# Four graph layers in one kernel: layer-norm passes moved from GpSimd to VectorE, leaky rectifier as one ScalarE function, last product stored by row tiles, all queues re-ordered

## What was changed

- `norm` for all 16 pairs is on VectorE; a path on ScalarE (`shift`) is added and used by none. The semaphores of the normalisation steps are now one for all layers.
- The edge term `exp(leaky_relu(e))` was two `Exp` passes (slope 1 and slope 0.2) over each tile on ScalarE and a maximum on VectorE (`e_max`). It is now one `Prelu` pass on each tile and one `Exp` pass over both, all on ScalarE. The product `xw2_mm` loses two columns.
- The last step of each graph (`hid`, `x_out`, `store`) goes by row tiles of 128, and `hid_mm` takes two PSUM banks.
- The loads go in another order, the two parts of the first weight are waited for apart, and `DUE`, `FIRST_BANK` and `ON` are new throughout.
- Four filler matmuls are added ahead of `w_all_mm` of graph 3.

```diff
-HALF_STEPS = ("context", "c_inv", "inv_wide", "inv_mm", "inv_rows", "c_cols", "c_hi", "c_lo")
+HALF_STEPS = ("context", "c_inv", "inv_wide", "inv_mm", "inv_rows", "c_cols", "c_hi", "c_lo", "hid", "x_out", "store")
 DUE = {
-    "load_x": (0, 357, 714, 816), "load_w": (51, 459, 510, 204, 765, 918, 867, 306, 663), "load_qk": (102,),
-    "load_wv": (153,), "load_adj": (408, 612, 255, 561), "stats0": (306, 708, 1048, 1164),
...
+    "load_x": (0, 153, 357, 510), "load_w": (51, 255, 306, 459, 714, 765, 816, 867, 918), "load_qk": (102,),
+    "load_adj": (204, 408, 561, 612), "stats0": (306, 788, 1170, 1400), "moments0": (386, 868, 1337, 1622),
...
 ON = {
-    "norm0": "VPPP", "adj_t": "AAVA", "split_lo": "-PPPPPVPP", "norm1": "PPPP", "x1_bias": "VPPP",
-    "turned": "AAAAAAVVVVAAAVAAVAVVAAAAAAVAAAVA", "adj_hi": "PPAP", "adj_lo": "PPPP", "inv_rows": "VVVVAAVA",
-    "c_hi": "PPAAAPAA", "c_lo": "PPPVPPPP", "x2_bias": "PPPP", "norm2": "PPPV", "norm3": "PPVP", "xw1": "VVVA",
-    "alpha": "VVPV", "alpha_lo": "PPPV", "xw0": "VAAA", "y1_lo": "PVPV", "xw0_bias": "PVVP",
+    "norm0": "VVVV", "split_lo": "-PPPPPPVP", "adj_t": "VAAA", "norm1": "VVVV", "x1_bias": "VPPP", "adj_hi": "PPPP",
+    "adj_lo": "PPPV", "turned": "AVAAVAAAAAVVVAAAAAAVAAAAAAAAAAAA", "inv_rows": "AVVVVVAA", "c_hi": "PPPPPPAP",
+    "c_lo": "VPPPPPPP", "x2_bias": "PPPP", "norm2": "VVVV", "norm3": "VVVV", "xw1": "AAVA", "alpha": "PVPV",
+    "alpha_lo": "PPVV", "y1_lo": "VPPV", "xw0": "AAAA", "xw0_bias": "PVVP",
 }
 FILL = {
+    ("w_all_mm", 3): 4,
 }
...
                 if step == "store":
-                    sp.wait_ge(s_out, g + 1)
-                    sp.dma_start(out[g].rearrange("(t p) d -> p t d", p=P), x_even[:, g]).then_inc(s_stored, 16)
+                    r = n % NT
+                    sp.wait_ge(s_out, n + 1)
+                    sp.dma_start(out[g, r * P:(r + 1) * P], x_even[:, g, r]).then_inc(s_stored, 16)
...
                     for r in range(NT):
-                        nc.scalar.activation(spare[:, g, 0, r], whole("xw2_mm", g)[:, 0:N], ACT.Exp, bias=e_bias[:, g, r, 0:1])
-                        last = nc.scalar.activation(spare[:, g, 1, r], whole("xw2_mm", g)[:, 0:N], ACT.Exp,
-                                                    bias=e_bias[:, g, r, 1:2], scale=0.2)
+                        last = nc.scalar.activation(spare[:, g, 0, r], whole("xw2_mm", g)[:, 0:N], ACT.Prelu,
+                                                    bias=e_bias[:, g, r, 0:1], alpha=0.2)
                     last.then_inc(s_e, 1)
+                if step == "e_pow":
+                    act.wait_ge(s_e, g + 1)
+                    nc.scalar.activation(flat(spare[:, g, 0]), flat(spare[:, g, 0]), ACT.Exp).then_inc(s_e_pow, 1)
...
-                if step == "e_max":
-                    dve.wait_ge(s_e, g + 1)
-                    nc.vector.tensor_tensor(spare[:, g, 0], spare[:, g, 0], spare[:, g, 1], ALU.max).then_inc(s_e_max, 1)
...
                 if step == "hid":
-                    dve.wait_ge(s_hop_ps, g + 1)
+                    r = n % NT
+                    dve.wait_ge(s_hop_ps, n + 1)
                     hold(dve, "xw0_bias", g)
-                    scaled_add(spare[:, g, 1], banks("hid_mm", g, D), a_inv[:, g, 1], rows[:, g], s_hid)
+                    nc.vector.scalar_tensor_tensor(out=spare[:, g, 1, r], in0=banks("hid_mm", g, D)[:, r], scalar=a_inv[:, g, 1, r:r + 1],
+                                                   in1=rows[:, g, r], op0=ALU.mult, op1=ALU.add).then_inc(s_hid, 1)
```

More of the change, by code:

```diff
@@ new lines @@
+    "load_x": (0, 153, 357, 510), "load_w": (51, 255, 306, 459, 714, 765, 816, 867, 918), "load_qk": (102,),
[5 rows of a table added]
+    "rows_sb": (850,), "cols": (860,), "adj_turn": (1044, 1272, 1546, 1726),
+    "split_lo": (0, 1064, 1192, 1454, 1867, 1994, 2191, 2331, 2523), "vqk0": (1099, 1550, 2302, 2511),
+    "adj_t": (1110, 1373, 1612, 2172), "near_k_mm": (1182, 1593, 2486, 2576), "w_own": (1299, 1722, 2596, 2798),
+    "w_all_mm": (1525, 1814, 2666, 2850), "w_max": (1569, 1859, 2745, 3075), "w_exp": (1662, 1953, 2813, 3151),
@@ new lines @@
+    "wv_turn": (1683,), "wv_t": (1749,), "w_prob": (1825, 2121, 2896, 3450), "dots_mm": (1835,),
[7 rows of a table added]
+    "scores": (3405, 3406, 3407, 3408, 3500, 3843, 3844, 3845, 4641, 4642, 4643, 4644, 4965, 4966, 4967, 4990, 5960,
+        5961, 5962, 5964, 6100, 6242, 6243, 6244, 7269, 7270, 7271, 7272, 7364, 7452, 7467, 7495),
+    "masked": (3544, 3613, 3682, 3751, 4025, 4094, 4163, 4383, 4755, 4836, 4905, 4974, 5200, 5269, 5371, 5440, 6072,
+        6141, 6210, 6279, 6538, 6607, 6687, 6756, 7382, 7451, 7520, 7589, 7735, 8005, 8074, 8308),
@@ new lines @@
+    "neg": (3629, 3698, 3767, 3836, 4162, 4307, 4323, 4468, 4840, 4936, 4990, 5059, 5340, 5356, 5456, 5525, 6161,
+        6246, 6295, 6422, 6694, 6710, 6772, 6841, 7515, 7536, 7673, 7689, 7820, 8099, 8243, 8392),
+    "probs": (3662, 3760, 3858, 4029, 4225, 4493, 4591, 4716, 4911, 5057, 5155, 5375, 5594, 5692, 5790, 5888, 6194,
+        6292, 6390, 6536, 6731, 6829, 7073, 7171, 7548, 7646, 7744, 7842, 7940, 8233, 8331, 8478),
+    "adj_hi": (3953, 5108, 6352, 7603), "adj_lo": (4035, 5213, 6567, 7837),
@@ new lines @@
+    "probs_turn": (4040, 4083, 4127, 4179, 4382, 4598, 4736, 4921, 5183, 5433, 5477, 5521, 5807, 5850, 5916, 6056,
+        6336, 6481, 6524, 6710, 7018, 7225, 7365, 7408, 7688, 8036, 8080, 8265, 8450, 8494, 8538, 8682),
+    "turned": (4176, 4232, 4323, 4371, 4452, 4814, 4862, 5009, 5253, 5546, 5554, 5614, 5892, 5986, 6035, 6132, 6488,
+        6634, 6683, 6825, 7269, 7318, 7431, 7479, 8038, 8136, 8184, 8429, 8628, 8677, 8726, 8801),
+    "c_inv": (4371, 4824, 5543, 6054, 6676, 7337, 7994, 8748),
@@ new lines @@
+    "inv_wide": (4398, 4857, 5592, 6089, 6727, 7364, 8062, 8829),
+    "context": (4435, 5082, 5706, 6380, 6917, 7587, 8581, 8890),
+    "inv_mm": (4553, 5226, 5894, 6895, 7062, 7731, 8726, 9008),
+    "inv_rows": (4689, 5338, 5952, 6939, 7244, 7804, 8774, 9052),
+    "c_cols": (5108, 5509, 6020, 6987, 7349, 7899, 8828, 9114),
+    "c_hi": (5178, 5557, 6126, 7086, 7400, 7947, 8876, 9212),
[11 rows of a table added]
+    "edge_mm": (10420, 10768, 11403, 11994), "edge_exp": (10493, 10824, 11451, 12038),
+    "e_pow": (10565, 10896, 11555, 12110), "alpha": (10634, 11003, 11700, 12205),
@@ L93 @@
+    "alpha_hi": (10771, 11079, 11877, 12281), "alpha_lo": (10840, 11163, 12033, 12350),
[3 rows of a table added]
+    "hid": (11806, 11913, 12165, 12310, 12874, 12914, 13082, 13122),
+    "x_out": (11953, 11993, 12270, 12528, 13002, 13042, 13162, 13202),
+    "store": (12007, 12057, 12324, 12582, 13056, 13106, 13216, 13266),
 }
 FIRST_BANK = {
-    "turn0": (7, 4, 5, 5), "cols_turn": (6,), "rows_mm": (0,), "adj_turn": (5, 6, 7, 4), "v0_mm": (2, 0, 2, 5),
-    "w_all_mm": (6, 4, 0, 7), "wv_turn": (4,), "dots_mm": (7,), "turn1": (1, 4, 1, 0), "k1_mm": (4, 2, 5, 0),
@@ L98 @@
-    "q1_mm": (1, 4, 1, 5), "v1_mm": (0, 7, 2, 6),
-    "scores": (7, 3, 2, 1, 3, 0, 6, 5, 2, 7, 4, 0, 5, 6, 7, 4, 2, 7, 4, 5, 0, 3, 1, 7, 0, 2, 3, 5, 0, 2, 1, 3),
-    "probs_turn": (4, 7, 4, 3, 6, 7, 4, 3, 2, 3, 0, 3, 3, 6, 3, 2, 4, 5, 4, 0, 3, 1, 6, 7, 7, 5, 6, 4, 5, 1, 7, 3),
[3 rows of a table removed]
+    "turn0": (7, 4, 5, 3), "rows_mm": (0,), "cols_turn": (6,), "v0_mm": (2, 0, 5, 2), "adj_turn": (5, 7, 5, 7),
+    "w_all_mm": (6, 6, 7, 0), "wv_turn": (4,), "dots_mm": (4,), "turn1": (1, 6, 5, 6), "k1_mm": (4, 3, 5, 2),
@@ L104 @@
+    "q1_mm": (7, 6, 2, 5), "v1_mm": (1, 5, 7, 0),
+    "scores": (5, 0, 4, 7, 1, 0, 4, 7, 1, 0, 7, 4, 6, 0, 3, 7, 2, 7, 5, 1, 4, 2, 0, 7, 4, 1, 5, 2, 6, 3, 4, 0),
+    "probs_turn": (3, 2, 1, 0, 4, 6, 3, 1, 1, 1, 0, 3, 1, 0, 3, 0, 5, 3, 6, 4, 6, 7, 0, 7, 7, 6, 1, 3, 4, 6, 1, 0),
[3 rows of a table added]
 }
 ON = {
-    "norm0": "VPPP", "adj_t": "AAVA", "split_lo": "-PPPPPVPP", "norm1": "PPPP", "x1_bias": "VPPP",
-    "turned": "AAAAAAVVVVAAAVAAVAVVAAAAAAVAAAVA", "adj_hi": "PPAP", "adj_lo": "PPPP", "inv_rows": "VVVVAAVA",
@@ L134, with nth, on_scalar @@
          "xw2_mm": (2, "edge_exp"), "xw1_mm": (1, "xw1"), "y1_mm": (2, "y1"), "xw0_mm": (1, "xw0"),
-         "hid_mm": (1, "hid")}
+         "hid_mm": (2, "hid")}
 def told(step, n, by):
     return ON[step][:n + 1].count(by)
+def nth(plan, name):
+    steps = [(step, g) for _, step, g, _ in plan if step[:-1] == name]
+    return {(int(step[-1]), g): n + 1 for n, (step, g) in enumerate(steps)}
+def on_scalar(step):
+    _, name, g, _ = step
+    return name[:-1] == "shift" and ON["norm" + name[-1]][g] == "A"
 def uses_before(plan):
@@ L167, in graph_layers_kernel @@
     PLAN = steps_in_order()
+    nth_stats, nth_mean, nth_rstd = nth(PLAN, "stats"), nth(PLAN, "moments"), nth(PLAN, "rstd")
+    nth_shift = nth([s for s in PLAN if on_scalar(s)], "shift")
     BANK_BEFORE = uses_before(PLAN)
@@ L190, in graph_layers_kernel @@
         moments = sb("moments", [P, G, 4, NT, 2])
+        shift = sb("shift", [P, G, 4, NT])
         var_eps = sb("var_eps", [P, G, 4, NT])
```

(135 more changed lines are left out.)

34 lines of the change are left out of this document (removed), and 51 rows, old and new, of tables (DUE, FIRST_BANK).

## The computation

```python
h = jnp.maximum(_layernorm(x), 0.0);  x = x + L0(h, adj)   # one weight per node, softmax over nodes
h = jnp.maximum(_layernorm(x), 0.0);  x = x + L1(h, adj)   # attention, 8 heads, scores * 2 adj, softmax
h = jnp.maximum(_layernorm(x), 0.0);  x = x + L2(h, adj)   # (adj @ (h @ W + b)) / neighbours
h = jnp.maximum(_layernorm(x), 0.0);  x = x + L3(h, adj)

def L3(X, A):                          # Wv, bv, aw, ab, Wk[3], bk[3]
    Xw = X @ Wv + bv
    sj, si = Xw @ aw[:d, 0], Xw @ aw[d:, 0]
    e = jax.nn.leaky_relu(sj[:, None, :] + si[:, :, None] + ab[0], negative_slope=0.2)
    alpha = A * jnp.exp(e)
    T = alpha / (alpha.sum(-1, keepdims=True) + 1e-12)
    H, Xk = 0, X
    for k in range(3):
        H = H + Xk @ Wk[k] + bk[k];  Xk = T @ Xk
    return jax.nn.relu(H)
```

## The kernel as it stood

| | before |
|---|---|
| time, median of 3 runs | 161.23 us (160.24 to 161.55) |
| the profiled execution: its time | 160.12 us |
| the profiled execution: span of its slowest core | 158.2 us |
| TensorE matmul busy | 136.6 us (86%) |
| VectorE busy | 123.5 us (78%) |
| ScalarE busy | 93.0 us (59%) |
| GpSimd busy | 96.0 us (61%) |
| mean granted TensorE clock, cores 0 to 7 | 0.946 to 0.978 |

### Profiler output for the unedited kernel

How to read it: one execution, slowest core, us unless ns; L and a number is a source line. 1 busy time by engine, 2 the same in 40 slices (tenths; PEclk the granted TensorE clock), 3 DMA queues, 4 the chain that set the end, 5 groups by cost and what they waited for, 6 DMA issues and landing times.

```text
span 158.2 us, 3572 instructions; the slowest of 8 cores (156.2 to 158.2 us)
## 1 busy us (share of the span) xinstructions
PE 136.6 (86%) x1204; PEld 124.0 (78%) x1204; DVE 123.5 (78%) x421; ACT 93.0 (59%) x259; POOL 96.0 (61%) x128
## 2 busy tenths in 40 slices
PE   5937989899969999999999696994998995999980
PEld 5717988898869779698796675974998995999970
DVE  3514358999998899899998697967488985888992
ACT  0622337633617998999996896954215652557220
POOL 1104799999818669650457499999672059570330
PEclk9995699689987999999999999999599999999999
DMA  4899900000000000000000000000000000001013
GB/s 145 177 306 302 267 34 4 0 0 0 6 0 0 2 4 2 4 0 0 4 0 2 6 0 0 4 0 0 0 4 0 0 4 2 0 0 66 4 66 133
DMA packets 6439, 6.13 MB, mean 39 GB/s; under 512 B 523, under 2 KB 6422, under 8 KB 6422
## 3 DMA queue, kind: packets, MB, share of 16 engines
q1 hardware_dynamic: 6256, 5.90, 12.6%
q10 hardware_dynamic: 166, 0.01, 0.2%
HBM read 4.86 MB, written 1.05 MB: 37 GB/s over the span
## 4 chain that ended last, share of the span: by engine, by line
PE 32%; DVE 29%; POOL 13%; issue 8%; SPq 6%; DMA 5%; ACT 5%; DVEq 0%; POOLq 0%; ACTq 0%
PE work L836 20%; POOL spare L334 8%; DMA x_even<-in_x 5%; PE work L830 5%; DVE heads L761 4%; DVE stats L687 4%; PE work L934 3%; SPq L371 3%; DVE x_odd L605 3%; POOL rstd L426 3%; DVE var_eps L695 2%; PE work L950 2%; SPq L368 2%; DVE spare L605 2%; DVE xt_hl L702 2%
## 5 line engine op out<-in xcount | busy, mean ns | idle before, releaser
L525 ACT ACTIVATE heads<-heads,s_neg 128x256 f32<-128x256 f32 x64 | 31.8, 504 | 4.1 <-POOL s_neg L405 4.1
L334 POOL TENSOR_SCALAR spare<-x_odd,moments,rstd 128x256 f32<-128x256 f32 x20 | 25.9, 1300 | 0.4
L426 POOL TENSOR_TENSOR rstd<-var_eps,half 128x2 f32<-128x2 f32 x16 | 11.7, 731 | 21.6 <-DVE var_eps L695 21.6
L761 DVE CUSTOM_DVE_ANT_0 heads<-work,adj_n 128x256 f32<-128x256 f32 x64 | 23.2, 417 | 0.8 <-PE work L934 0.4
L836 PE MATMUL work<-w_v,xt_hl 128*128 128x384 f32 (+1 forms) x96 | 19.3, 362 | 0.5 <-DVE xt_hl L702 0.5
L836 PE MATMUL work<-w_h,xt_hl 128*128 128x256 f32 (+1 forms) x144 | 18.8, 284 | 0.0
L836 PEld LDWEIGHTS work<-w_v,xt_hl 128*128 128x128 f32 x96 | 17.9, 230 | 0.7 <-issue 0.7
L830 PE MATMUL work<-ident,heads 128*128 128x128 f32 x128 | 18.0, 277 | 0.1
L836 PEld LDWEIGHTS work<-w_h,xt_hl 128*128 128x128 f32 x144 | 17.7, 189 | 0.2 <-issue 0.2
L830 PEld LDWEIGHTS work<-ident,heads 128*128 128x128 f32 x128 | 14.0, 141 | 3.0 <-issue 1.9
L405 POOL TENSOR_SCALAR s_neg<-s_top 128x2 f32<-128x2 f32 x32 | 7.3, 237 | 14.6 <-DVE s_top L761 14.5
(11 more groups left out here) (147 smaller groups left out, 326.0 us busy)
## 6 DMA issues: line engine op xcount, KB each, us to landing
x_even<-in_x SPq DMA_DIRECT2D x4, 256.0 KB, 7.8
adj_n<-in_adj SPq DMA_DIRECT2D x4, 256.0 KB, 7.8
out_x<-x_even SPq DMA_DIRECT2D x4, 256.0 KB, 2.5
heads<-in_L_gnn_Wk SPq DMA_DIRECT2D x3, 256.0 KB, 8.1
heads<-in_L_gnn_W_v SPq DMA_DIRECT2D x1, 256.0 KB, 3.1
x_odd<-in_L_gnn_Wv SPq DMA_DIRECT2D x1, 256.0 KB, 6.0
heads<-in_L_gnn_Wv SPq DMA_DIRECT2D x1, 256.0 KB, 6.2
heads<-in_L_gnn_Wq SPq DMA_DIRECT2D x1, 256.0 KB, 7.9
```

Source lines behind the costliest of these rows:

```text
L334: last = e.tensor_scalar(x_norm(g)[:, r, :], x_in(layer, g)[:, r, :], moments[:, g, layer, r, 0:1], rstd[:, g, layer, r:r + 1], ALU.subtra ...
L426: nc.gpsimd.tensor_tensor(rstd[:, g, layer], var_eps[:, g, layer], half[:, :], ALU.pow).then_inc(s_rstd[layer], 1)
L525: last = nc.scalar.activation(at, at, ACT.Exp, bias=s_neg[:, n, r:r + 1], accum_out=p_sum[:, n // HG, r, n % HG:n % HG + 1])
L761: last = nc.vector.tensor_tensor_reduce(heads[:, slot, r * N:(r + 1) * N], whole("scores", n)[:, r * N:(r + 1) * N], adj_n[:, g, r, :], SC ...
```

## On the chip

Change in run time: -8.2%.

The kernel after took 148.27 us (median of 4 runs, 147.21 to 150.2) beside 161.25 us for the kernel before: a ratio of 0.918, interval 0.908 to 0.928. That is 13.0 us off, where 4.5 us had been forecast. The profiled execution took 149.23 us; its slowest core, core 7, has a span of 147.4 us.

A forecast was written before the change was run, and what follows sets the result against it. The prediction held that no one engine bounds the kernel throughout, the chain passing mostly between TensorE and VectorE. From 161.2 us it took 3.7 us for norm passes and 0.8 us for the end: 156.7 us, range 152.5 to 161.5 us.

The forecast's parts named there:

- the sum itself: Whole kernel: 161.2 us less 3.7 us for norm passes and 0.8 us for the last steps, giving 156.7 us.
- the order of loads: Load queue: the new order was taken as worth nothing on balance, since the bytes are the same.
- The norm term: Norm passes moved from GpSimd to VectorE: 3.7 us saved, some two fifths of at most 8.7 us.
- The forecast of VectorE's load: VectorE: 10.7 us of norm tiles added, copies, maximum and about two passes removed; some 3.5 us fuller, about 127 us.
- The term for the end: Behind the last matmul: VectorE's final pair halves, first row tile finished under the second's matmuls; 0.8 us saved.
- The rival: Attention stretch: norms in VectorE's queue delay score passes, ending near 164 us; chance of slower by over 1% 0.14.

## Looking back

### Why the prediction was wrong in size

The direction was right and the time was not: 13.0 us came, 4.5 us had been forecast (161.2 to 156.7 us), and 148.3 us lies below the range of 152.5 to 161.5 us.

**The main cause.** The new order of all queues, loads and banks among them, together with the new assignment of steps to engines makes most of the gain. With all of the change but the order the kernel took 160.5 us, within 1% of before; with the new order and the old assignment it took 156.9 us; with both, 148.3 us. Every engine takes its steps in one fixed order, so a step that is late holds up all that stands behind it. What went is TensorE's idle time: 21.7 us before and 11.7 us after in the median core, 10.0 of the 12.1 us that its span lost.

**The step that failed** is the sum itself: it had a term for the norm pass and a term for the end, and none for the order or the assignment. It put the order of loads at nothing "on balance", since the bytes are the same, and it spoke of the new order only as a risk. In its place the runs showed 12.2 us for the new order and 8.6 us for the new assignment, each taken away alone; the two overlap and do not add. With the norm passes put back on GpSimd and all else new, the kernel still gained 6.6 us (154.4 us). The old order of loads, put back alone, cost 3.7 us. The trace before had a sign of it: TensorE was 86% busy, VectorE 78%, and TensorE's single waits of 1.7 to 3.5 us were for three different releasers (GpSimd, VectorE and a load), which no faster norm pass could all remove.

**The norm term** was 3.7 us, two fifths of a bound of 8.7 us. The bound was the norm pass's 12.7 us on the chain that ended last, shrunk from 1.30 to 0.41 us for a tile (12.7 x 0.68, as it was written, is 8.6). Alone, in the old order, the move was worth 2.9 us; undone in the new order it cost 6.2 us. Neither is over the bound, and the mechanism is there: before, TensorE waited 5.0 us for norm passes on GpSimd, after it waits 1.5 us for those on VectorE. The share of the bound depends on the order: with the norms alone in the old one VectorE rose from 123.5 to 131.6 us, and TensorE's new waits there, up to 2.2 us, were for VectorE. The forecast of VectorE's load, about 127 us, was too high by 3.4 us: it is 123.6 us. The norm tiles added 13.4 us and not 10.7 us, but seven wide copies left instead of the four copies and two passes counted, and small steps that the forecast didn't count fell as well: the sixteen variance steps of the normalisations went from 5.1 to 2.7 us.

**The clock** was missing. In the slowest core before, the granted clock fell three times behind the head, each time after TensorE had stood for 1.1 to 2.1 us, and each fall took 1.7 us of full clock; in the slowest core after it fell not once there. The median core's mean clock went from 0.957 to 0.977; of the span of 157.0 us before, 0.02 is some 3 us, an estimate. It is rather an upper one, as TensorE's busy time, in which a low clock shows, fell by 1.5 us in the median core (135.2 to 133.75 us).

**The term for the end** came out in size and not in mechanism, which is luck. The forecast was 0.8 us, because VectorE's final pair of steps would halve when the first row tile was finished under the second tile's matmuls. About 1.0 us was measured from the last matmul to the end of the span, but both tiles' steps still stand behind the matmuls: VectorE's part fell by 0.3 us (1.64 to 1.31 us), and the other 0.7 us came behind it, where the last store is 128 KB and not 256 KB.

**The rival** was that norms in the middle of VectorE's queue would hold up the score passes and end near 164 us. In the old order this happened in part: the norms alone brought 2.9 us instead of up to 8.7, with waits for VectorE ahead of the score products. In the new order the new assignment, which takes seven wide copies off VectorE, kept it away: with the old assignment VectorE was busy for 128.5 us and the kernel took 156.9 us, with the new one 123.6 us and 148.3 us. (The maximum, 3.1 us of VectorE, went with `Prelu` and is in neither.)

**Still open:** the single shares of `Prelu`, the filler matmuls and the banks, which were not run alone, and which stretch of the new order earns most. The 12.2 us of the order are those of slots, loads and banks together. With the old order up to the end of the attention and the new one behind it, on banks of its own, the kernel took 168.7 us, slower than with either, with waits of TensorE that look like waits for PSUM banks; that the banks are the reason is not shown.

### What to carry to other kernels

When several engines walk fixed queues and none is the limit, count the limiting engine's idle time and the length of its single waits before the change: that, and not only the pass that is made faster, is what a new order can win, and here the whole change took 10 us off the idle time. Order and assignment must be planned together and for the costs the trace shows: here the new assignment in the old order was no gain, the old assignment in the new order gave up 8.6 us, and a table joined from two orders took 20 us more than the new one. A long wait of TensorE can cost more than its length: three waits of 1.1 to 2.1 us were each followed by a fall of the clock worth another 1.7 us. Two others, of 1.7 and 1.8 us, were not, so look at the clock behind each wait before you put a price on it.

### What the hardware showed that was not expected

A norm tile on VectorE takes 0.41 us, but 4 of the 32 took 1.37 us, each of them begun while a GpSimd pass over 512 columns of two tensors was under way. All tiles of one input (count, then shortest, median and longest in ns), and one of the four in the timeline of the kernel after, 106 to 109 us:

```profile
L720 DVE TENSOR_SCALAR spare<-x_odd,moments,rstd x24: 399/407/1374, 33.1 to 123.6; 128x256 f32<-128x256 f32 x24
...
106.42 1.69 DVE L720 TENSOR_SCALAR spare<-x_odd,moments,rstd 128x256 f32<-128x256 f32 x2
106.64 1.31 POOL L364 TENSOR_TENSOR x_even<-x_odd,bias_rows 128x512 f32<-128x512 f32 x1 [0.77 <-DVE x_odd L799]
```

The two tiles of this pass need 0.73 us elsewhere in the same trace; here they need 1.69 us. The first, begun 0.22 us ahead of GpSimd's add, took 0.40 us; the second, begun 0.10 us behind its start, took 1.36 us and ended 0.16 us behind the add's end. The other three end 0.14 or 0.15 us behind a pass of GpSimd. The remaining 28 tiles took 0.40 to 0.49 us, those beside GpSimd's `rstd` power and its other short passes among them. The four stretched ones add 4 x 0.96 = 3.8 us and put the mean of 32 at 0.53 us. The Trainium skill (SBUF — State Buffer, SBUF: two separate sides) describes a port pair that VectorE in a two-port mode and GpSimd take in turns for a whole instruction, whoever starts first; that the tile begun first was not held and the one begun second was agrees with it. But a tile begun at 112.01 us, 0.11 us behind the start of a `rstd` power on GpSimd, took 0.41 us all the same; here the measurement decides, and the traces leave the reason open. Part of the gain of moving a pass from GpSimd to VectorE is lost to what is left on GpSimd.

`Prelu` followed by `Exp` needed no second table load: the trace has a single one, of 1.28 us, before and after. A `Prelu` tile took 468 ns beside 476 to 481 ns for the `Exp` tiles it replaced, so the two forms cost 5.8 us and 7.6 us of ScalarE in all, besides the 3.1 us of the maximum on VectorE.
